# Moving the three bf16 casts of an edge-record batch from VectorE to ScalarE in the counting loop

**Trace summary.** One profiled execution on the slowest core, in us unless ns is written; L12 is line 12 of the kernel. 1 busy time (PEld: TensorE's weight loads), 2 busy tenths in 40 slices (PEclk: granted clock), 3 DMA queues, 4 the chain that ended last, 5 costly groups with the idle time before them and its releaser, 6 DMA issues. The chain is left out here.

```text
span 1392.0 us, 33657 instructions
## 1 busy us (share of the span) xinstructions
PE 1054.2 (76%) x9008; PEld 738.0 (53%) x9008; DVE 1122.5 (81%) x5345; ACT 833.3 (60%) x2576; POOL 951.2 (68%) x1173
## 2 busy tenths in 40 slices
PE   1227576665778989999758998898988998898854
PEld 0101000010157889887547776676776777677642
DVE  8979798897956767565458989888898979898767
ACT  5367577575722101022348979888798879888633
POOL 4667777575777777574068888888888888888510
PEclk9855555565557999999557869878798869888655
DMA  8000000000010000012465545555555555555801
GB/s 305 0 19 22 17 22 17 19 18 18 17 28 18 23 19 22 16 51 82 135 184 141 145 130 149 138 137 143 136 146 138 141 134 146 137 146 138 67 1 23
DMA packets 102739, 117.93 MB, mean 85 GB/s; under 512 B 28289, under 2 KB 86556, under 8 KB 102428
## 3 DMA queue, kind: packets, MB, share of 16 engines
q0 software_dynamic: 35584, 56.95, 17.3%
q1 hardware_dynamic: 65180, 50.51, 13.3%
q10 hardware_dynamic: 1792, 8.36, 1.5%
HBM read 91.69 MB, written 24.04 MB: 83 GB/s over the span
## 5 line engine op out<-in xcount | busy, mean ns | idle before, releaser
L1027 POOL DMA_INDIRECT row_ring<-target_rows,rec_ring x464 | 452.1, 974 | 106.1 <-issue 75.8
L439 POOL DMA_INDIRECT edge_records<-record_ring,row_i x416 | 404.5, 972 | 130.1 <-issue 130.1
L354 PE MATMUL ps_counts<-dst_hot,src_hot 128*128 128x500 bf16 x416 | 199.7, 583 | 142.6 <-issue 89.7
L354 PEld LDWEIGHTS ps_counts<-dst_hot,src_hot 128*128 128x128 bf16 x416 | 28.5, 104 | 313.3 <-ACT src_hot L493 170.4
L1095 ACT ACTIVATE turn<-ps_turn 128x512 bf16<-128x512 bf16 x232 | 138.0, 595 | 82.5 <-PE ps_turn L1042 79.9
L1076 PE MATMUL ps_sum<-row_ring,edge_weight 128*128 128x65 f32 x928 | 185.2, 333 | 1.7 <-DVE sum_slots L1177 1.4
L1103 ACT ACTIVATE by_src<-neg,score 128x128 f32<-128x128 bf16 x464 | 159.8, 393 | 42.1 <-DVE hidden_relu L1168 39.5
L1051 PE MATMUL ps_hid<-parts_of_pair,turn 128*128 128x145 bf16 x1392 | 176.9, 261 | 2.2 <-DVE hidden_sum L1151 1.9
L746 DVE TENSOR_SCALAR dst_hot<-iota_cols,column_in_window 128x500 bf16<-128x500 f16 x416 | 145.7, 391 | 34.5 <-issue 34.5
L1151 DVE TENSOR_TENSOR hidden_sum<-ps_hid,row_ring 128x290 f32<-128x290 f32 x232 | 105.1, 453 | 81.4 <-PE ps_hid L1053 44.1
L1089 ACT ACTIVATE edge_weight<-by_src,shift 128x128 f32<-128x128 f32 x464 | 157.7, 387 | 4.0 <-DVE shift L1184 4.0
(11 more groups left out here) (251 smaller groups left out, 2273.7 us busy)
## 6 DMA issues: line engine op xcount, KB each, us to landing
parts_of_pair<-source_rows SPq DMA_DIRECT2D x232, 108.8 KB
edge_records<-pad_records ACTq DMA_DIRECT2D x8, 986.0 KB, 12.5
rec_ring<-edge_records SPq DMA_DIRECT2D x58, 136.0 KB
row_ring<-target_rows,rec_ring POOLq DMA_INDIRECT x464
edge_records<-record_ring,row_i POOLq DMA_INDIRECT x416
attr_ring<-in_attr SPq DMA_DIRECT2D x26, 112.0 KB
source_rows<-adjacency SPq DMA_DIRECT2D x25, 108.8 KB
target_rows<-adjacency SPq DMA_DIRECT2D x25, 104.5 KB
```

The source lines that it names most:

```text
L354: last = nc.tensor.matmul(ps_c[s][:], src_hot[:, s, j, :], dst_hot[:, s, j, :], start=(j == 0), stop=(j == 1))
L439: pool.indirect_dma_start(table[:, :], bass.IndirectOffsetOnAxis(ap=row_i[:, t:t + 1], axis=0), ring[:, j % SLOTS, k, :], None).then_inc(s ...
L1027: pool.indirect_dma_start(rows[:, t, :], None, qtable[:, :], bass.IndirectOffsetOnAxis(ap=rec[:, t, 0:1].bitcast(I32), axis=0)).then_inc(g ...
```

**Old kernel.**

| | before |
|---|---|
| time, median of 3 runs | 1396.11 us (1395.22 to 1397.42) |
| time of the profiled execution | 1393.79 us, span 1392.0 us |
| PE busy | 1054.2 us (76%) |
| DVE (VectorE) busy | 1122.5 us (81%) |
| ACT (ScalarE) busy | 833.3 us (60%) |
| POOL (GpSimd) busy | 951.2 us (68%) |
| `src_hot` instructions of the counting loop | start from 78.9 us to 389.6 us |
| indirect DMAs of the record batches (L439) | issued from 76.3 us to 645.2 us |

**Task.**

```python
edge_index = jnp.stack([src, dst])
h = jnp.maximum(_layernorm(x, axis=-1), 0.0)
x = x + _L0_gnn_ref(h, edge_index, ...)      # three GCN convolutions: A_norm @ (h W_k) + b_k, relu between
h = jnp.maximum(_layernorm(x, axis=-1), 0.0)
x = x + _L1_gnn_ref(h, edge_index, edge_attr_16, ...)  # attention over edges, softmax by src, then a GRU
# in _L1_gnn_ref, for each edge:
feat = jnp.concatenate([x[src], edge_weights, x[dst]], axis=1)   # edge_weights: 16 numbers of the edge
h = jax.nn.relu(feat @ W_att1.T + b_att1)
scores = (h @ W_att2.T + b_att2)[:, 0]
```

**Change tried.** In the counting loop, for its 13 batches (numbers 2 to 14), ScalarE makes the three casts (the first part twice, then the second part) and VectorE makes the head copy and the two differences. The work of a batch is spread over steps of the loop: ScalarE casts the first part at its step k, VectorE takes the first difference at its step k+2, ScalarE casts that at its step k+3, and VectorE takes the second difference at its step k+5. k is the step at which VectorE prepared the whole batch before. Three new semaphores order the four pieces. The batches outside the loop keep the old `prepare()`.

```diff
@@ -243,7 +243,8 @@
                          "var_ready", "std_ready", "adj_diagonal"))
 
 
-    prepared, gated, split = (sem(n) for n in ("batch_prepared", "gated", "attr_split"))
+    prepared, gated, split, first_part, rest_ready, second_part = (
+        sem(n) for n in ("batch_prepared", "gated", "attr_split", "attr_first_part", "attr_rest_ready", "attr_second_part"))
     scattered = [sem(f"scattered{k}") for k in range(SLOTS)]
     rest = mem("attr_rest", [P, BATCH, ED])
     count_mem, conv_mem = mem.rest(), mem.rest()
@@ -346,6 +347,17 @@
         return [(tile[:, 0, :], one), (tile[0:main, 1, :], two[0:main]), (tile[main:whole, 1, :], two[main:whole]),
                 (tile[whole:whole + 1, 1, 0:E - at], dram[at:E].unsqueeze(0))]
     assert E // PAIR == NP - 1
+
+    EARLY, FIRST = 2, 10
+    shared = range(EARLY, EARLY + len(range(FIRST, NP + 2, BATCH)))
+
+    def shared_at(i, after):
+
+        i -= FIRST + after
+        return EARLY + i // BATCH if i >= 0 and i % BATCH == 0 and EARLY + i // BATCH in shared else None
+
+    def parts_in_ring(j):
+        return ring[:, j % SLOTS, :, 2:REC].bitcast(BF16).rearrange("p t (b c) -> p t b c", c=ED)
 
     columns = adj[:, 0:NB * AC].rearrange("p (b c) -> p b c", c=AC)
 
@@ -478,7 +490,18 @@
             at = (NB - 1) * step
             nc.scalar.activation(adj[:, at:at + BN], keep["identb"][:, 0:BN], ACT.Copy).then_inc(diagonal, 1)
 
-            for i in range(NP + 1):
+            for i in range(NP + 3):
+                j = shared_at(i, 0)
+                if j is not None:
+                    act.wait_ge(attr_sem[j % ASLOTS], attr_landed(j))
+                    if j >= SLOTS:
+                        act.wait_ge(scattered[j % SLOTS], 16 * BATCH * (j // SLOTS))
+                    nc.scalar.activation(parts_in_ring(j)[:, :, 0, :], attr_in[:, j % ASLOTS, :, :], ACT.Copy)
+                    nc.scalar.activation(parts_in_ring(j)[:, :, 3, :], attr_in[:, j % ASLOTS, :, :], ACT.Copy).then_inc(first_part, 1)
+                j = shared_at(i, 3)
+                if j is not None:
+                    act.wait_ge(rest_ready, j - EARLY + 1)
+                    nc.scalar.activation(parts_in_ring(j)[:, :, 1, :], rest[:], ACT.Copy).then_inc(second_part, 1)
                 if i < NP:
                     if i == 0:
                         act.wait_ge(indexed, 1)
@@ -486,7 +509,7 @@
                         last = nc.scalar.activation(apart[:, i % R, j, :], keep["iota"][:, 0:P], ACT.Abs,
                                                     bias=lo_s[:, j, i:i + 1], scale=-1.0)
                     last.then_inc(apart_ready, 1)
-                if i >= 1:
+                if 1 <= i <= NP:
                     act.wait_ge(apart_ready, i)
                     if i > R:
                         act.wait_ge(counted, i - R)
@@ -707,6 +730,7 @@
 
             def prepare():
                 j = next(batches)
+                assert j not in shared
                 s, a = j % SLOTS, attr_in[:, j % ASLOTS, :, :]
                 if j == 0:
                     v.wait_ge(var_ready, 1)
@@ -737,7 +761,7 @@
 
             load = Loads(v, "window", N - 1, LOADED)
             for i in range(NP + 2):
-                if i >= 2 and (i - 2) % LOADED == 0:
+                if 2 <= i and (i - 2) % LOADED == 0:
                     at = load(win_i, i - 2)
                 if i < NP:
                     if i >= R:
@@ -751,8 +775,16 @@
                         v.wait_ge(added, i - 2)
                     win = columns[:, :, bass.ds(at[(i - 2) % LOADED], W)]
                     nc.vector.tensor_tensor(win, win, ps_c[(i - 2) % R][:].rearrange("p (b c) -> p b c", c=W), ALU.add).then_inc(added, 1)
-                if i >= 10 and (i - 10) % 16 == 0:
-                    prepare()
+                j = shared_at(i, 2)
+                if j is not None:
+                    next(batches)
+                    v.wait_ge(first_part, j - EARLY + 1)
+                    nc.vector.tensor_copy(ring[:, j % SLOTS, :, 0:2].bitcast(I32), hdr[:, j * BATCH:(j + 1) * BATCH, :].bitcast(I32))
+                    nc.vector.tensor_tensor(rest[:], attr_in[:, j % ASLOTS, :, :], parts_in_ring(j)[:, :, 0, :], ALU.subtract).then_inc(rest_ready, 1)
+                j = shared_at(i, 5)
+                if j is not None:
+                    v.wait_ge(second_part, j - EARLY + 1)
+                    nc.vector.tensor_tensor(parts_in_ring(j)[:, :, 2, :], rest[:], parts_in_ring(j)[:, :, 1, :], ALU.subtract).then_inc(prepared, 1)
             v.wait_ge(added, NP)
 
             with v.If(wide != 0):
```

**Estimate beforehand.** VectorE was taken to bound the counting loop. Freed casts give 9 us if tied to the scatters, up to 14 us if not, less some tenths a batch for ScalarE's lost lead: about -11 us, 1385 us, range 1375 to 1395.

**Outcome.** Faster: a run takes 0.63% less time than it did.

The changed kernel takes 1387.15 us (median of 4 runs, 1386.95 to 1388.56) against 1396.26 us: a ratio of 0.9937, 95% interval 0.992 to 0.9954, that is 9.1 us faster, between 6.4 and 11.2. The profiled executions took 1386.95 and 1393.79 us.

The account below looks back on a forecast made before the run.

Parts of the forecast that it names:

- VectorE bounds the loop, and the freed casts shorten it: Counting loop: VectorE runs without gaps; moving its casts frees about 1.1 us a batch, 14 us over 13 batches.
- ScalarE has room for the casts: Counting loop: ScalarE idles 4.2 us a batch, against three casts at 0.42 us each, 1.3 us.
- Some tenths a batch: Counting loop: ScalarE loses its four-pair lead waiting for the first difference, perhaps costing VectorE this much, partly hidden.
- The slow pace is tied to GpSimd's scatters: Counting loop: VectorE's 1.26 us a pair looks tied to GpSimd's scatters; gain 9 us if tied, up to 14 if loosened.
- A batch cannot go under 20.76 us while tied: Counting loop: 21.46 us a batch less GpSimd's 0.70 us wait for VectorE is the floor, a 9 us gain over 13 batches.
- Nothing behind the loop swallows the gain: After the counting loop: the table is scattered 47 us before the attention asks, so the gain stays whole.
- The way to the other side: Counting loop: ScalarE's two hand-overs starve TensorE and VectorE 1.5 us a batch, adding 5 us, 1401 us; slower 0.11.

**Why the prediction was right in time and direction, and wrong in three terms.**

The prediction was 1385 us, from 1375 to 1395, faster; measured were 1387.15 us against 1396.26 us, 9.1 us less where 11 were forecast. The main cause of the gain: VectorE, which bounds the counting loop, is rid of three casts per batch, which by itself takes 18.7 us off the loop (measured with the hand-over moved out of the way). The main cause of its being small: ScalarE waits for VectorE's first difference, loses its lead of about four pairs, and VectorE pays for it one pair later, 11.7 us in all. What is left is 7.0 us in the traces. The pieces read one by one give nearly the same: 17.9 us of VectorE's work gone, less 10.4 us of new waits at its adds, is 7.5 us.

- **VectorE bounds the loop, and the freed casts shorten it: right, but the freed time was mis-sized.** The loop fell by 7.0 us and the span of the trace by 6.9 us. The forecast left 1.05 us of a batch's 2.14 us with VectorE, which is about the sum of the durations of the head copy and the two differences (0.20, 0.41 and 0.43 us). But VectorE's instructions overlap, and from start to start the three hold it for 0.76 us. So 1.38 us a batch is freed and not 1.1, 17.9 us over 13 batches and not 14. With ScalarE's cast of the second part four steps later, so that the hand-over costs nothing, the loop is 18.7 us shorter than that of the kernel before (283.5 against 302.2). With one scatter a batch instead of 16 a preparation holds VectorE only 1.73 us, so 0.97 us a batch, 12.6 us, is freed, and the kernel with the later cast is 13.9 us shorter (265.7 against 279.6); that this is near the forecast's 14 is luck.
- **ScalarE has room for the casts: right.** Each takes 0.40 to 0.42 us there, as estimated, and with the cast of the second part four steps later VectorE waits for nothing at its adds.
- **"Some tenths a batch" for ScalarE's lost lead, "partly hidden by the tie" (VectorE's slow pace beside the scatters): the step that failed.** It measured 0.9 us a batch: moving ScalarE's cast of the second part from step k+3 to k+7 alone took 11.7 us off the loop with all scatters and 12.2 us with few, and the kernel with it took 1374.49 us against 1392.82 us of the kernel before. The tie hid almost none of it. The mechanism was named rightly; the size was not worked out. In the trace of before, a `src_hot` that starts as soon as TensorE has freed its buffer shows ScalarE as far ahead as its ring of four lets it be. A wait that ties it to VectorE's current step throws that lead away, and then VectorE waits while ScalarE's cast, the next `src_hot` and TensorE's product follow one another: 2.5 us in the batch looked at, of which VectorE could fill 1.8.
- **The slow pace is tied to GpSimd's scatters: right, shown by taking them away.** With one scatter a batch instead of 16, the loop of the kernel before lost 22.5 us. The two `dst_hot` of a pair take 0.76 us in most pairs with all scatters and 0.60 us in nearly all with few, and in the slow pairs the two engines run in step, as the timeline of the changed kernel shows, where `dst_hot` starts 0.29 us after each of these scatters:

```profile
208.41 0.96 POOL L451 DMA_INDIRECT edge_records<-record_ring,row_i  x1 [0.31 <-issue]
208.70 0.76 DVE L770 TENSOR_SCALAR dst_hot<-iota_cols,column_in_window 128x500 bf16<-128x500 f16 x2
...
209.67 0.96 POOL L451 DMA_INDIRECT edge_records<-record_ring,row_i  x1 [0.30 <-issue]
...
209.96 0.76 DVE L770 TENSOR_SCALAR dst_hot<-iota_cols,column_in_window 128x500 bf16<-128x500 f16 x2
```

- **A batch cannot go under 20.76 us while tied: wrong.** With the cast of the second part four steps later and all scatters there, two gates of GpSimd followed each other in 20.40 us, and nine of VectorE's twelve batches took 19.6 to 20.4 us; the other three hold an idle stretch of some 8 us, as in the kernel before. 20.76 had been read from a batch in which GpSimd had waited for VectorE. Taking off that wait of 0.70 us left in a slower restart: from the gate to the first scatter GpSimd took 0.65 us there (200.25 to 200.90 us) and 0.34 us with the later cast (219.83 to 220.17 us). So the 9 us that the floor gave for the tied case came close to the measured gain by chance; the account that the runs give is 18.7 us freed and 11.7 us handed back, net 7.0 in the traces.
- **Nothing behind the loop swallows the gain: right.** GpSimd still idles 47.2 us between the last record and the attention.
- **The way to the other side, hand-overs costing 1.5 us a batch against 1.1 us freed, was close.** They cost 0.9 us against 1.4 us freed. With one scatter a batch instead of 16 only 1.0 us is freed, and the loop of the changed kernel is only 1.8 us shorter than that of the kernel before, less than single runs of one kernel differ (3.8 us).

What the runs do not settle: which part of a scatter delays VectorE. The Trainium skill, page "SBUF — State Buffer", section "Who interferes with whom", says that VectorE's casts and tensor_scalar can take, in a fast mode, a port pair shared with GpSimd, and that one then blocks the other for a whole instruction. The traces fit that in kind: `dst_hot` (a tensor_scalar) and two of the casts are slower beside scatters, by 42 and about 140 ns each on average, and the add out of PSUM is not. The blocking itself was not looked at alone, nor were a scatter's instruction and its transfers taken apart.

**What to carry to other kernels.**

An engine that runs ahead through a ring can lose its whole lead at the first wait for the engine that it leads, so place such a wait as many steps later as it is ahead: here four steps were worth more (11.7 us) than what the change itself had gained (7.0 us in the loop). Count each hand-over by what it takes from the lead of every engine on the way, not by the length of the moved instruction. Size what is taken off an engine from start to start in the trace, not from durations, which overlap. And before calling a partner's pace a floor, look whether the partner was waiting in the stretch from which it was read, and what its restart cost behind the wait.

**What the runs showed of the hardware.**

VectorE is slowed while GpSimd issues indirect DMAs, and GpSimd hardly at all: a scatter takes as long in the counting loop as behind it, where VectorE makes no `dst_hot`. In the kernel before its mean is 973 ns from 92 to 360 us and 971 ns from 400 to 640 us, and in either stretch most scatters start 1.26 us apart. So it is VectorE that falls into GpSimd's step: one pair per scatter, 1.26 us, where VectorE with few scatters needs 1.10 us. That costs the loops of the three kernels 17.3 to 22.5 us.

The slowing does not meet every instruction alike. Of the casts of 128x256 f32 that VectorE makes in the kernel before, the first of a batch takes 443 ns with all scatters and 302 ns with few, but the one right behind it 276 and 283 ns. ScalarE's casts take 400 to 417 ns with few or all.

A duration of VectorE is not what an instruction costs it: the two differences last 0.41 us each, but the next instruction starts 0.33 to 0.34 us after each of them.
